# Four equal portions of TensorE's products between the scores of an attention kernel, later slots for the other engines' work, and the softmax sum scaled by VectorE

### What does this kernel compute?

```python
q = rmsnorm((layernorm(x) @ q_proj_w.T) split in 32 heads of 128, q_norm_w)   # 512 rows of x in all
k = rmsnorm((ctx @ k_proj_w.T) split in 8 heads, k_norm_w)                    # 2 x 512 rows of ctx
v = (ctx @ v_proj_w.T) split in 8 heads
attn = softmax(q @ k.T / sqrt(128) + mask)       # 4 q heads share one k head, 512 keys
x = x + (attn @ v, heads side by side) @ o_proj_w.T
x = x + ffn(layernorm(x))                        # one dense product of 512 x 512 and a choice of rows and columns
```

### Which lines change?

TensorE's order: each slot behind the scores gets 9 of the unit's 36 other matmuls: with h=0 three of the four key tiles of probabilities x values, with h=1 the fourth and half of the q projection, with h=2 its other half and one head of the output projection, with h=3 the other three heads. The product with the values comes one unit later than its first half did. The pieces of ScalarE, VectorE and GpSimd move to other slots to suit: the q normalisation (square, sum, power, scaling, low part, transposition) is spread over more slots, the output projection's sum is taken one unit later, and the weight pieces are split in other slots. The factor 2^12: ScalarE's copy of the inverted sum is dropped; instead VectorE multiplies the sum by 2^-12 ahead of the reciprocal, and GpSimd and VectorE use the one inverse.

The diff, without the tiles' and semaphores' names and some lines of the first group:

```diff
@@ -72,8 +72,8 @@
     NK = T * HALVES
     LN_TILES = TT + 1
 
-    Q_SPLIT = {(2, 2): 0, (3, 0): 1, (3, 2): 2, (0, 0): 3}
-    O_SPLIT = {(0, 2): 0, (1, 0): 1, (1, 2): 2, (2, 0): 3}
+    Q_SPLIT = {(2, 2): 0, (3, 1): 1, (3, 2): 2, (0, 1): 3}
+    O_SPLIT = {(0, 2): 0, (1, 1): 1, (1, 2): 2, (2, 1): 3}
     FIRST_Q_SPLIT = {(0, 0): 0, (0, 1): 1, (0, 2): 2, (0, 3): 3}
 
     def q_piece(g, tt, h, first_group, last_group):
...
@@ -292,13 +291,13 @@
             def group(g, first_group=False, last_group=False, last_load=False):
                 for tt in range(TT):
                     u = TT * g + tt
-                    turns_q = past(u, 1) and (not last_group or tt <= 1)
+                    turns_q = past(u, 2) and (not last_group or tt <= 2)
                     for h in range(R):
                         if first_group and (tt, h) == (1, 0):
                             sp.wait_ge(v_proj_done, NK)
+                        if h == 0 and turns_q:
+                            turn_q(u + 1, (tt + 1) % TT, (tt + 1) % 2)
                         turn_probs(R * u + h, u, tt, h)
-                        if h == 1 and turns_q:
-                            turn_q(u + 2, (tt + 2) % TT, tt % 2)
                         q, k = q_piece(g, tt, h, first_group, last_group)
                         if q is not None and not last_group and not (last_load and tt > 0):
                             load_q_piece(q + 1, k)
...
@@ -405,17 +404,19 @@
             k_proj(T - 1, 1)
             k_turn(T - 1, 0)
 
-            def q_proj(v, tt, q, parity):
-                pe.wait_ge(q_normed, 3 if isinstance(v, int) and v == 3 else v - 1)
-                if isinstance(v, int) and v == 4:
-                    pe.wait_ge(q_lo, 3)
-                for c in range(C):
+            def q_proj(v, tt, q, parity, chunks):
+                if chunks[0] == 0:
+                    pe.wait_ge(q_normed, 3 if isinstance(v, int) and v == 3 else v - 1)
+                    if isinstance(v, int) and v == 4:
+                        pe.wait_ge(q_lo, 3)
+                for c in chunks:
                     if tt == 0:
                         pe.wait_ge(wq_lo, C * q + c + 1)
                     for n, (a, b) in enumerate(PASSES):
                         last = nc.tensor.matmul(Q_BANK[(tt + 1) % 2][:], xT[:, a, c, tt * P:(tt + 1) * P], w_parts[:, q_slot[parity], b, c],
                                                 start=(c == 0 and n == 0), stop=(c == C - 1 and n == 2))
-                last.then_inc(q_proj_done, 1)
+                if chunks[-1] == C - 1:
+                    last.then_inc(q_proj_done, 1)
 
             def scores(i, g, tt, h):
                 if past(i, R):
...
@@ -448,26 +449,27 @@
                 if key_tiles[-1] == TB - 1:
                     last.then_inc(pv_done, 1)
 
-            def o_proj(u, g, tt, parity):
-                pe.wait_ge(attn_lo, u + 1)
-                if past(u, 1):
-                    pe.wait_ge(acc_added, u)
-                elif u == 0:
-                    pe.wait_ge(v_lo, NK)
-                for h in range(R):
+            def o_proj(u, g, tt, parity, heads=range(R)):
+                if heads[0] == 0:
+                    pe.wait_ge(attn_lo, u + 1)
+                    if past(u, 1):
+                        pe.wait_ge(acc_added, u)
+                    elif u == 0:
+                        pe.wait_ge(v_lo, NK)
+                for h in heads:
                     if tt == 0:
                         pe.wait_ge(wo_lo, R * g + h + 1)
                     for n, (a, s) in enumerate(PASSES):
                         last = nc.tensor.matmul(OP[:], attnT[:, tt % 2, a, h * P:(h + 1) * P], w_parts[:, o_slot[parity], s, h],
                                                 start=(h == 0 and n == 0), stop=(h == R - 1 and n == 2))
-                last.then_inc(o_proj_done, 1)
+                if heads[-1] == R - 1:
+                    last.then_inc(o_proj_done, 1)
 
             def group(g, parity, first_group=False, last_group=False):
 
                 for tt in range(TT):
                     u = TT * g + tt
                     v = u + 3
-                    has_v = not last_group or tt == 0
                     prev = (g, tt - 1) if tt >= 1 else (g - 1, TT - 1)
                     prev2 = (g, tt - 2) if tt >= 2 else (g - 1, tt + 2)
                     prev3 = (g, tt - 3) if tt >= 3 else (g - 1, tt + 1)
...
@@ -480,24 +482,39 @@
                         scores(i, g, tt, h)
                         if first_group and (tt, h) == (0, 0):
                             first_q_turn(2)
+                            v_proj(T - 1, 0)
                         if first_group and (tt, h) == (0, 1):
                             k_turn(T - 1, 1)
-                        if first_group and (tt, h) == (0, 2):
-                            v_proj(T - 1, 0)
-                        if first_group and (tt, h) == (1, 1):
+                        if first_group and (tt, h) == (0, 3):
                             v_proj(T - 1, 1)
-                        if h == 0 and past(u, 2):
-                            pv(u - 2, *prev2, range(TB // 2, TB))
-                        if h == 1 and has_v:
-                            q_proj(v, (tt + 3) % TT, g + 1 if tt else g, (parity + 1) % 2 if tt else parity)
-                        if last_group and (tt, h) == (1, 0):
-                            o_proj(u - 3, *prev3, (parity + 1) % 2)
-                        if h == 2 and last_group and tt >= 1:
-                            o_proj(u - 2, *prev2, parity if tt >= 2 else (parity + 1) % 2)
-                        elif h == 2 and past(u, 3):
-                            o_proj(u - 3, *prev3, parity if tt >= 3 else (parity + 1) % 2)
-                        if h == 3 and past(u, 1):
-                            pv(u - 1, *prev, range(0, TB // 2))
+                        q_args = (v, (tt + 3) % TT, g + 1 if tt else g, (parity + 1) % 2 if tt else parity)
+                        o_parity = parity if tt >= 3 else (parity + 1) % 2
+                        if last_group and tt >= 1:
+                            if (tt, h) == (1, 0):
+                                pv(u - 2, *prev2, range(0, 3))
+                            if (tt, h) == (1, 1):
+                                pv(u - 2, *prev2, range(3, TB))
+                            if (tt, h) in ((1, 2), (2, 1)):
+                                o_proj(u - 3, *prev3, (parity + 1) % 2)
+                            if tt >= 2 and h == 0:
+                                pv(u - 2, *prev2, range(TB // 2, TB))
+                            if tt >= 2 and h == 2:
+                                o_proj(u - 2, *prev2, parity)
+                            if h == 3:
+                                pv(u - 1, *prev, range(0, TB // 2))
+                        elif h == 0:
+                            if past(u, 2):
+                                pv(u - 2, *prev2, range(0, 3))
+                        elif h == 1:
+                            if past(u, 2):
+                                pv(u - 2, *prev2, range(3, TB))
+                            q_proj(*q_args, range(0, C // 2))
+                        elif h == 2:
+                            q_proj(*q_args, range(C // 2, C))
+                            if past(u, 3):
+                                o_proj(u - 3, *prev3, o_parity, range(0, 1))
+                        elif past(u, 3):
+                            o_proj(u - 3, *prev3, o_parity, range(1, R))
                         if last_group and (tt, h) == (TT - 1, 2):
                             y_turn(0)
 
...
@@ -689,12 +706,6 @@
-            def scale_inverse(i, h):
-
-                act.wait_ge(inv_ready, i + 1)
-                nc.scalar.activation(inv_wide[:, h:h + 1], inv_total[:, h:h + 1], ACT.Copy,
-                                     scale=P_SCALE).then_inc(inv_scaled, 1)
-
...
@@ -719,20 +728,23 @@
                         if (tt, h) in O_SPLIT:
                             act.wait_ge(wo_loaded[O_SPLIT[tt, h]], 16 * g + 16)
                             w_scale(WO_STAGE, O_SPLIT[tt, h], wo_scaled)
-                        if h == 1 and past(u, 2):
-                            attn_part(u - 2, tt % 2)
-                        if h == 2 and has_v:
+                        if last_group and tt >= 1:
+                            if h == (2 if tt == 1 else 1):
+                                attn_part(u - 2, tt % 2)
+                        if h == 3 and has_v:
                             q_square(v, Q_BANK[tt % 2], (tt + 1) % 2)
                         if first_group and (tt, h) == (0, 0):
                             first_q_part(2)
                         if first_group and (tt, h) == (0, 1):
                             k_part(T - 1, 1)
                         exponentials(i, h)
-                        if first_group and (tt, h) == (0, 2):
+                        if h == 2 and past(u, 2) and not (last_group and tt >= 1):
+                            attn_part(u - 2, tt % 2)
```

(58 more changed lines are left out.)

### What does the profiler show before the change?

The page is one execution under the profiler, slowest core; times in us unless marked ns, Lnnn a source line. Parts: engine busy times, 40 slices in busy tenths (PEclk is TensorE's granted clock), DMA queues, the critical chain, the costliest instruction groups (busy, mean ns, idle before and its releaser), DMA issues.

```text
span 495.8 us, 8712 instructions
## 1 busy us (share of the span) xinstructions
PE 452.0 (91%) x2129; PEld 204.9 (41%) x2129; DVE 383.1 (77%) x842; ACT 279.6 (56%) x690; POOL 264.3 (53%) x326
## 2 busy tenths in 40 slices
PE   3799999989869999989999999999999999888894
PEld 1255555444324444434444434444444344333452
DVE  4976665456788788888877888888778888868786
ACT  1244453256567667766666676666766676655420
POOL 5733332234766666566666665665666656654300
PEclk9999999998989999999999999999999999989998
DMA  7961002003897888898988888788888886666502
GB/s 246 346 205 50 0 9 76 1 1 72 164 184 167 167 165 167 166 165 167 179 165 169 164 163 166 168 172 167 167 168 172 154 168 129 127 127 108 106 2 85
DMA packets 180518, 68.70 MB, mean 139 GB/s; under 512 B 167632, under 2 KB 167760, under 8 KB 180368
## 3 DMA queue, kind: packets, MB, share of 16 engines
q1 hardware_dynamic: 180496, 68.45, 64.4%
HBM read 26.22 MB, written 1.05 MB: 55 GB/s over the span
## 4 chain that ended last, share of the span: by engine, by line
PE 36%; issue 22%; DVE 18%; POOL 8%; ACT 7%; DMA 4%; SPq 2%; POOLq 1%; DVEq 1%; ACTq 0%
PE scores L325 7%; POOL rms L1161 5%; PE pv L445 5%; PE o_proj L461 4%; DVE stage L962 4%; PE scores L429 4%; PE o_proj L325 4%; PE pv L325 4%; DVE ring L956 3%; DMA ctx_mem<-stage 3%; DVE stage L787 3%; ACT squares L677 2%; PE q_proj L416 2%; DVE w_parts L787 2%; ACT stage L684 2%
## 5 line engine op out<-in xcount | busy, mean ns | idle before, releaser
L1201 POOL TENSOR_SCALAR stage<-ring,inv_total 128x512 f16<-128x512 f32 x128 | 96.0, 750 | 128.2 <-DVE inv_total L949 125.4
L689 ACT ACTIVATE ring<-ring,neg_max 128x512 f32<-128x512 f32 x128 | 91.6, 715 | 80.5 <-DVE neg_max L956 80.5
L962 DVE SCALAR_TENSOR_TENSOR stage<-ring,inv_wide,stage 128x512 f16<-128x512 f32 x128 | 110.8, 865 | 14.2 <-POOL stage L1201 13.8
L445 PE MATMUL pv<-ctx_mem,vals 128*128 128x512 f16 x384 | 94.1, 382 | 15.4 <-DMA ctx_mem<-stage 15.3
L429 PE MATMUL scores<-kT,qT 128*128 (+1 forms) x384 | 103.5, 382 | 2.1 <-DVE normed L807 2.1
L461 PE MATMUL o_proj<-w_parts,stage 128*128 128x512 f16 x384 | 89.7, 384 | 6.5 <-DVE acc L973 3.6
L956 DVE CUSTOM_DVE_ANT_0 ring<-scores,mask 128x512 f32<-128x512 f32 x128 | 86.5, 676 | 7.5 <-PE scores L429 7.5
L1146 POOL TENSOR_TENSOR w_parts<-stage,w_parts 128x512 f16<-128x512 f32 (+1 forms) x68 | 79.5, 1169 | 6.7 <-issue 1.0
L445 PEld LDWEIGHTS pv<-ctx_mem,vals 128*128 (+1 forms) x384 | 36.1, 98 | 66.5 <-issue 27.7
L1161 POOL TENSOR_TENSOR rms<-ss_eps,neg_half 128x4 f32<-128x4 f32 x48 | 59.4, 1237 | 4.0
L461 PEld LDWEIGHTS o_proj<-w_parts,stage 128*128 128x128 f16 x384 | 37.4, 99 | 53.6 <-DVE stage L787 7.1
(11 more groups left out here) (98 smaller groups left out, 501.4 us busy)
## 6 DMA issues: line engine op xcount, KB each, us to landing
stage<-in_wq SPq DMA_DIRECT2D x36, 256.0 KB, 3.5
stage<-in_wo SPq DMA_DIRECT2D x32, 256.0 KB, 3.6
stage<-in_wk SPq DMA_DIRECT2D x8, 256.0 KB, 6.2
ctx_mem<-stage SPq DMA_TRANSPOSE x128, 3.2
stage<-in_wv SPq DMA_DIRECT2D x4, 256.0 KB, 5.0
ring<-in_wv SPq DMA_DIRECT2D x4, 256.0 KB, 7.7
acc<-in_x SPq DMA_DIRECT2D x1, 1024.0 KB, 10.6
stage<-in_ctx SPq DMA_DIRECT2D x1, 1024.0 KB, 5.3
```

The lines of the kernel that those rows point to most:

```text
L445: last = nc.tensor.matmul(PV[:], vals[:, a, b * TB + k, ds(g, 1), :].rearrange("p o d -> p (o d)"), pT[:, tt % 2, s, k], start=(k == 0 and ...
L689: nc.scalar.activation(ring[:, h], ring[:, h], ACT.Exp, bias=neg_max[:, h:h + 1], scale=-1.0, accum_out=total[:, h:h + 1]).then_inc(exp_re ...
L962: nc.vector.scalar_tensor_tensor(probs[:, h, LO], ring[:, h], inv_wide[:, h:h + 1], probs[:, h, HI], ALU.mult, ALU.subtract).then_inc(p_lo, 1)
L1201: nc.gpsimd.tensor_scalar(probs[:, h, HI], ring[:, h], inv_total[:, h:h + 1], P_SCALE, ALU.mult, ALU.mult).then_inc(p_hi, 1)
```

### How long did it take before?

| what | us |
|---|---|
| time, median of 3 runs (lowest to highest) | 495.87 (495.49 to 495.99) |
| the profiled execution's own time | 497.91 |
| its span, first to last instruction | 495.8 |
| busy in the span: TensorE matmul | 452.0 (91%) |
| VectorE | 383.1 (77%) |
| ScalarE | 279.6 (56%) |
| GpSimd | 264.3 (53%) |
| mean granted TensorE clock, share of full speed | 0.986 |

### What happened to the run time?

Run time stayed within half a per cent, down by 0.47%.

| | us, median | ratio to before, 95% interval |
|---|---|---|
| before, 5 runs beside it | 495.87 | |
| after, 5 runs | 493.54 (492.73 to 494.22) | 0.9953 [0.9934, 0.9971] |

The change makes the kernel faster by 0.47%, about 2.3 us, where 485 us was forecast, a gain of 2.2%. The span of the profiled execution falls from 495.8 to 492.4 us.

The account below looks back on a forecast made before the run. VectorE was taken to bound a unit at 10.5 us, just above TensorE's 10.36 us. 495.9 - 12.6 (0.45 us in some 28 units) + 1.5 for the first units and last group gave about 485 us, range 478 to 495 us.

Parts of the forecast that it names:

- TensorE's floor is 10.36 us a unit and does not set the unit before the change: Attention units: 48 matmuls need 10.36 us on TensorE, while a unit takes 10.99 us.
- The new order removes nearly all of VectorE's waits: Within attention units: a slot or more between links of the cross-engine chain removes nearly all of VectorE's waits.
- the two waits that the prediction named: VectorE in attention: 19.5 us in 30 units for ScalarE's squares, 13.8 us for GpSimd's high part.
- the 1.8 that it set out to explain: VectorE in attention: 1.8 us a unit beyond its 9.2 us busy, taken as waits in a cross-engine chain.
- ScalarE's copy leaves the way to the low part: Attention units: ScalarE's copy no longer stands ahead of the low part; no separate size given.
- Four multiplies with their waits add 0.8 us a unit: VectorE in attention: four small multiplies, each with a wait, at 0.2 us each from the reciprocal's 0.154 us.
- Slowed low parts bring VectorE to 10.4 to 10.6 us: VectorE in attention: about 10.0 us needed; one more long low part per unit gives 10.4 to 10.6 us.
- 0.45 us a unit were gained: Attention: at 10.5 us a unit, 0.45 us gained in some 28 full units, 12.6 us.
- The first units and the last group give back 1 to 2 us: Both ends: later product with the values leaves TensorE emptier first and more work last, costing 1 to 2 us.
- The strongest way to the other side: VectorE's order limits attention through its fuller fourth slot: 11.1 us a unit, about 500 us; chance of slower 0.13.

### Why was the prediction right in direction and wrong in size?

485 us was forecast; the kernel took 493.54 us, against 495.87 us before. The main cause first: the change makes a new order that by itself brings 18 us, and gives nearly all of it back with the multiply on VectorE. With the factor 2^12 put back on ScalarE and the new order kept, the kernel takes 477.41 us against 493.54 us with the whole change. What costs is the wait between the multiply and the reciprocal that needs it: with the multiply kept but the reciprocal taken of the unscaled sum, so that it does not wait for the multiply, the kernel takes 476.2 us. The multiply could cost so much only because VectorE had become the limit, and slowed low parts (VectorE's low half of the probabilities) filled it too: with them freed by cutting GpSimd's weight subtractions to 8 of 512 columns in six of the eight groups, and the multiplies and waits in place, the kernel takes 478.94 us.

A unit below is four heads of one tile of rows; its length is the mean of 16 units in the middle of one profiled execution.

- *TensorE's floor is 10.36 us a unit and does not set the unit before the change.* Right. With the new order and the factor back on ScalarE, TensorE is busy 50.00 of 50 us and a unit takes 10.36 us; before the change it took 11.01.
- *The new order removes nearly all of VectorE's waits.* Right: from 110 to 450 us the 19.5 us ahead of the square sums went to 0.0, and the 13.8 us ahead of the low parts to 5.4. But the two waits that the prediction named make 0.65 and 0.46 us a unit of the 1.8 that it set out to explain. It passed over the largest, for GpSimd's root mean square of q, 24.0 us in 29 units or 0.83 us a unit before and 0.0 after. The rows of before:

```profile
L807 DVE TENSOR_TENSOR normed<-q_proj,rms 128x512 f32<-128x512 f32 x15 | 10.4, 691 | 12.4 <-POOL rms L1161 12.4
...
L807 DVE TENSOR_TENSOR normed<-q_turn,rms 128x512 f32<-128x512 f32 x14 | 9.7, 691 | 11.6 <-POOL rms L1161 11.6
```

- *ScalarE's copy leaves the way to the low part.* It brought nothing that shows: VectorE waited 0.3 us for the copy from 110 to 450 us before, and with the copy back in the new order the low parts waited 0.0 us from 160 to 410.
- *Four multiplies with their waits add 0.8 us a unit.* Too small: multiply and reciprocal took 1.31 us a unit against about 0.3, so 1.0 us were added. Pricing the wait by the reciprocal's own 0.154 us left out that the instruction behind the reciprocal also starts later, up to 0.26 us after it instead of 0.07.
- *Slowed low parts bring VectorE to 10.4 to 10.6 us, just above TensorE's floor; 10.5 was taken.* This is the step that failed, by the size of its terms. Right was that VectorE becomes the limit and that GpSimd slows the low parts: with GpSimd's weight subtractions cut to 8 of 512 columns, the low parts' mean fell from 990 to 746 ns. But in one unit the low parts, up to the start of the next instruction, took 3.95 us after the change (0.77, 0.97, 0.66 and 1.55 us) against 3.12 before (0.66, 0.66, 1.13, 0.67), 0.83 us more where about 0.5 was allowed. Of that 0.22 us is a wait for the exponential, which the prediction named but gave no price (4.8 us in 22 waits from 160 to 410 us), and 0.61 us is the slowing. To the 9.2 us of before come 1.0 for the multiplies and 0.83 for these, 11.0 us; measured were 10.95 us, and a gain per unit of 0.06 us instead of 0.45. The gain was the small difference of two numbers near 11, so errors of 0.2 us in the multiplies and 0.3 us in the low parts and their waits ate it.
- *0.45 us a unit were gained.* A slip of the sum besides: 10.99 less 10.5 is 0.49, which over 28 units makes 13.7 us and a forecast of 483.7.
- *The first units and the last group give back 1 to 2 us.* Wrong in sign. By the first masks of units 0 and 3, the new kernel goes from 0.14 us late to 2.66 us ahead; it stands 1.51 us ahead at unit 4, 3.18 us at unit 28 and 3.4 us at the end of the span. So the beginning brought as much as the 24 units from 4 to 28 (1.67 us), by one profiled execution of each kernel; these two lie 3.4 us apart in their spans, where the medians lie 2.3 us apart. The timelines of TensorE, before and after, show where part of it comes from:

```profile
112.38 0.83 PE L429 MATMUL scores<-kT,qT 128*128 128x512 f16 x3 [2.13 <-DVE normed L807]
```

```profile
110.23 2.75 PE L324 MATMUL pv<-w_parts,ctx_mem 128*128 128x512 f16 x12
112.82 0.81 PE L430 MATMUL scores<-kT,qT 128*128 128x512 f16 x3
...
140.87 1.46 PE L430 MATMUL scores<-kT,qT 128*128 128x512 f16 x3 [4.20 <-DMA qT<-stage]
```

  Before, TensorE waited 2.13 us ahead of the second scores; now a value projection, moved ahead, fills that wait. From the first mask of unit 3 to that of unit 4 1.15 us of the lead are lost again. TensorE stood still for 4.20 us just ahead of unit 3, waiting for a transposed q, and its granted clock from 140 to 150 us was 0.53 of full speed, near the lower of its two levels (1.2 of 2.4 GHz). Before the change it stood still for 4.05 us there, for transposed probabilities, with 0.83 in the same stretch. No run separates the wait from the clock.

- *The strongest way to the other side was a VectorE at 11.1 us a unit, 500 us.* The mechanism named there, slowed low parts and waits for the exponential in VectorE's full order, was at work: the measured 10.95 us lies between it and the 10.5 us that were taken. By itself it did not hold the kernel back: with the factor on ScalarE the low parts are as slow (992 ns), the waits for the exponential as long (5.2 us from 160 to 410 us), and the unit takes 10.36 us.

What stays open: whether the full change gains as much when GpSimd's pieces are placed in slots away from the low parts, instead of shrunk. It was not tried.

### What carries over to other kernels?

When a change spreads waits out, sum the engine that comes next in line to within the size of the gain, start to start and with contention, before counting on the next floor: here VectorE at 10.95 us against TensorE's 10.36 us decided between a gain of 0.5% and one of 3.8%. Two dependent small instructions back to back on one engine are priced by the wait between them, not by their own time; here an engine with slack, ScalarE, did the scaling at no cost that shows. Other work between the two might do as well; that was not tried. Judge the parts of a change apart: the new order with the factor left on ScalarE gave -18.4 us, the multiply on VectorE in the old order +7.2 us, and neither shows in the -2.3 us of both.

### What did the runs show of the hardware?

- A wait of a 128x1 reciprocal for the 128x1 multiply just ahead of it puts 0.17 to 0.19 us between their starts, against 0.06 to 0.07 us without the wait; and in the unit shown the instruction behind starts 0.08 to 0.26 us after the reciprocal, against 0.07 us.
- A low part (two SBUF inputs, 128x512) that overlaps GpSimd's subtraction of a 128x512 piece ended 0.54 and 0.55 us after that subtraction ended in the unit shown, and took up to 1.63 us instead of 0.74.
- With the multiplies, their waits or the slowing of the low parts taken off VectorE, three different kernels came to the same 10.36 us a unit, TensorE's 48 matmuls back to back at a granted clock of 1.00 in those stretches.
